# Second-batch row sums by VectorE's accumulated output, with moved spreads, transposes and takes

**Profiler page.** How to read it: one execution, slowest core, us unless ns; L and a number is a source line. 1 busy time by engine, 2 the same in 40 slices (tenths; PEclk the granted TensorE clock), 3 DMA queues, 4 the chain that set the end, 5 groups by cost and what they waited for, 6 DMA issues and landing times.

```text
span 963.3 us, 11749 instructions
## 1 busy us (share of the span) xinstructions
PE 928.2 (96%) x4856; PEld 433.0 (45%) x4856; DVE 519.7 (54%) x940; ACT 243.4 (25%) x164; POOL 129.6 (13%) x146
## 2 busy tenths in 40 slices
PE   0999999999999999999999999999999999999998
PEld 0445545444444444444444444444444444444443
DVE  5778783868889896928346351515335152431111
ACT  3866767434443221302011101101010010100000
POOL 0000000451000000033323313031130302000000
PEclk9999999999999999999999999999999999999999
DMA  7997887996477522147786755536465554432110
GB/s 293 400 335 262 301 292 246 316 417 261 142 167 179 125 82 50 45 164 225 189 208 212 217 159 184 140 136 161 129 171 141 181 131 129 89 76 74 46 44 33
DMA packets 129688, 172.27 MB, mean 179 GB/s; under 512 B 76144, under 2 KB 78192, under 8 KB 123376
## 3 DMA queue, kind: packets, MB, share of 16 engines
q1 hardware_dynamic: 64272, 123.49, 39.8%
q0 software_dynamic: 7296, 33.56, 10.0%
q10 hardware_dynamic: 58080, 14.68, 8.4%
HBM read 104.60 MB, written 50.33 MB: 161 GB/s over the span
## 4 chain that ended last, share of the span: by engine, by line
PE 86%; DVE 6%; ACT 3%; DMA 3%; issue 2%; SPq 0%; DVEq 0%; ACTq 0%
PE acc L1152 23%; PE acc L1150 23%; PE acc L1151 23%; PE acc L1114 14%; DMA x_scratch<-resid 2%; ACT full L459 1%; DMA W<-in_x 1%; DVE W L701 1%; PE tpA L1084 1%; DVE scratch L801 1%; PE tpB L1084 1%; DVE bn L723 1%; DVE resid L719 1%; PE psC L1107 1%; ACT W L504 1%
## 5 line engine op out<-in xcount | busy, mean ns | idle before, releaser
L1150 PE MATMUL acc<-W,yT 128*128 128x512 f16 x1024 | 388.1, 379 | 0.0
L1151 PE MATMUL acc<-W,yT 128*128 128x512 f16 x1024 | 388.1, 379 | 0.0
L1152 PE MATMUL acc<-W,yT 128*128 128x512 f16 x1024 | 388.1, 379 | 0.0
L1114 PE MATMUL acc<-W 128*128 128x512 f16 x1024 | 230.0, 381 | 0.8 <-ACT W L476 0.8
L1019 DVE SCALAR_TENSOR_TENSOR resid<-acc,drv,resid 128x512 f32<-128x512 f32 x64 | 48.1, 752 | 299.6 <-PE acc L1152 298.8
L1152 PEld LDWEIGHTS acc<-W,yT 128*128 128x128 f16 x1024 | 100.2, 98 | 120.8
L1151 PEld LDWEIGHTS acc<-W,yT 128*128 128x128 f16 x1024 | 100.2, 98 | 120.6
L1150 PEld LDWEIGHTS acc<-W,yT 128*128 128x128 f16 x1024 | 100.2, 98 | 120.5
L1114 PEld LDWEIGHTS acc<-W 128*128 128x128 f16 x1024 | 98.1, 98 | 118.8 <-issue 6.7
L459 ACT ACTIVATE full<-yT,par,drv 128x2048 int16<-128x2048 f32 x32 | 66.7, 2091 | 20.6 <-DVE W L701 13.1
L526 ACT ACTIVATE rows<-full,small 128x2048 f16<-128x2048 f32 x6 | 23.2, 3868 | 189.3 <-DMA yT<-rows 137.1
(11 more groups left out here) (136 smaller groups left out, 587.8 us busy)
## 6 DMA issues: line engine op xcount, KB each, us to landing
yT<-in_ctx SPq DMA_DIRECT2D x32, 1024.0 KB, 8.7
W<-in_x SPq DMA_DIRECT2D x16, 1024.0 KB, 11.0
x_scratch<-resid SPq DMA_DIRECT2D x64, 256.0 KB, 5.3
resid<-x_scratch SPq DMA_DIRECT2D x64, 256.0 KB, 4.1
out<-resid SPq DMA_DIRECT2D x64, 256.0 KB, 2.5
full<-x_scratch SPq DMA_DIRECT2D x6, 1024.0 KB, 7.5
scratch<-in_x POOLq DMA_DIRECT2D x24, 256.0 KB, 3.6
scratch<-x_scratch SPq DMA_DIRECT2D x6, 1024.0 KB, 6.9
```

What stands on the lines that cost most here:

```text
L1114: last = nc.tensor.matmul(acc[i][:, :], u1T_rows(s // NC, r, None)[:, t * P:(t + 1) * P], u2[:, s % 2, t, :], start=(t == 0), stop=(t == T ...
L1150: nc.tensor.matmul(acc[bank][:, :], yh, wh, start=(t == 0), stop=False)
L1151: nc.tensor.matmul(acc[bank][:, :], yh, wl, start=False, stop=False)
L1152: last = nc.tensor.matmul(acc[bank][:, :], yl, wh, start=False, stop=(t == T - 1))
```

**Timings so far.**

- time, median of 3 runs: 964.02 us (963.83 to 964.43)
- the profiled execution's own time, its span: 965.11 us, 963.3 us
- TensorE matmuls busy: 928.2 us (96%)
- VectorE busy, ScalarE busy: 519.7 us (54%), 243.4 us (25%)
- granted TensorE clock: full in every slice
- TensorE, VectorE busy from 200 to 250 us: 48.23 us, 38.93 us
- TensorE, VectorE busy from 300 to 350 us: 50.00 us, 46.68 us
- one take of x (line 695), 128x2048: 0.75 us, 16 of them

**Computes.**

```python
def fake_quant(x, scale, zp):
    q = jnp.clip(jnp.round(x / scale + zp), 0.0, 255.0)
    return (q - zp) * scale

# x, ctx_4096: (2, 1024, 2048) and (2, 2048, 2048), fp32
x = x + jnp.matmul(fake_quant(_layernorm(x), s1, z1), fake_quant(ctx_4096, s2, z2))
w = _block_dequantize_3bit(weight_q3, weight_norm).reshape(2048, 2048)
x = x + jnp.einsum('bsi,oi->bso', _layernorm(x), w) + bias
```

**Change tried.**

`take_x` of the second batch's tiles becomes a scalar_tensor_tensor with an accumulated output, which leaves the row sums in `rowsum`, and the second batch's row-sum matmuls, their copy and their waits are removed. The spread stays behind the second product of a slice except in slices 4 and 5, where it stands behind the first. The two x transposes of half 7 stand behind products 0 and 1 (before: 0 and 2). In halves 4 to 6 ScalarE rounds and VectorE takes the second ctx piece ahead of the x tile.

```diff
@@ -158,7 +158,7 @@
         tp = [tpA, tpB]
         psC = stack.enter_context(nc.psum_tensor("psC", [P, N], fp32))
         tpW = stack.enter_context(nc.psum_tensor("tpW", [P, 2 * N], fp16))
-        sums = tpW[:, 0:2 * NT].bitcast(fp32)
+        sums = tpW[:, 0:2 * RT].bitcast(fp32)
 
         par_loaded = sem("par_loaded")
         bias_loaded = sem("bias_loaded")
@@ -584,13 +584,15 @@
                     if h in (4, 5, 6, 7):
                         transposed_x(h, 0, 1)
                     if h in (4, 5, 6):
+                        round_ctx(h + 2, 1)
                         round_x(h + 1, 0)
                     if h in (4, 5, 6, 7):
                         transposed_x(h, 1, 1)
                     units = UNITS_AT.get(h, ())
                     if len(units) > 1 and j == 0:
                         weights_high(units[0], 0, units[0] * 2, wf)
-                    round_ctx(h + 2, 1)
+                    if h not in (4, 5, 6):
+                        round_ctx(h + 2, 1)
                     if len(units) > 1 and j == 1:
                         weights_high(units[0], 0, units[0] * 2, wf)
                     if s == B * NC - 2 and j == 1:
@@ -692,7 +694,11 @@
                 dve.wait_ge(x_rounded, m + 1)
                 if not (isinstance(m, int) and m < 2):
                     dve.wait_ge(u1T_done, m * 2 - 2)
-                TS(rows[:, slot], x_q, 255.0, c1, ALU.min, ALU.subtract).then_inc(u1_ready, 1)
+                if m < RT:
+                    TS(rows[:, slot], x_q, 255.0, c1, ALU.min, ALU.subtract).then_inc(u1_ready, 1)
+                else:
+                    STT(rows[:, slot], x_q, 255.0, c1.to_broadcast([P, D]), ALU.min, ALU.subtract,
+                        accum_out=rowsum[:, m:m + 1]).then_inc(u1_ready, 1)
 
             def take_ctx(vp, slot, s, q):
                 dve.wait_ge(ctx_rounded, vp * 2 + (slot + 1))
@@ -707,9 +713,9 @@
                     dve.wait_ge(low_rows_ready, 1)
                 STT(shift, shift, low_rows, shift_f, ALU.mult, ALU.subtract).then_inc(shift_ready, 1)
 
-            def row_sums(b):
-                dve.wait_ge(rowsum_done, RT * (b + 1))
-                nc.vector.tensor_copy(rowsum[:, RT * b:RT * (b + 1)], sums[:, RT * b:RT * (b + 1)]).then_inc(rowsum_ready, 1)
+            def row_sums():
+                dve.wait_ge(rowsum_done, RT)
+                nc.vector.tensor_copy(rowsum[:, 0:RT], sums).then_inc(rowsum_ready, 1)
 
             def finish_x1(h, i, s):
                 dve.wait_ge(spread_ready, s + 1)
@@ -909,7 +915,7 @@
             take_x(4, 1)
             finish_x1(3, 2, 1)
             finish_x1(3, 3, 1)
-            row_sums(0)
+            row_sums()
             dve.wait_ge(normsall_loaded, 16)
             nc.vector.tensor_reduce(out=amax, in_=norms_all, axis=AX.X, op=ALU.max,
                                     apply_absolute_value=True).then_inc(amax_ready, 1)
@@ -918,8 +924,6 @@
                 shift_low(s)
                 if s == WPREP:
                     weights_words(0)
-                if s == NC + 1:
-                    row_sums(1)
 
                 def step(j):
                     h = j + 2 * s
@@ -938,9 +942,12 @@
                         if h == 7:
                             weights_in(0)
                         finish_x1(h, 1, s)
+                        if h in (4, 5, 6):
+                            take_ctx(h + 2, 1, s + 1, j * 2 + 1)
                         if pair:
                             take_x(pair, 0)
-                        take_ctx(h + 2, 1, s + 1, j * 2 + 1)
+                        if h not in (4, 5, 6):
+                            take_ctx(h + 2, 1, s + 1, j * 2 + 1)
                         if part:
                             x_partial(part, 1)
                         finish_x1(h, 2, s)
@@ -1003,7 +1010,8 @@
 
                 for j in range(2):
                     step(j)
-            dve.wait_ge(rowsum_ready, B)
+            dve.wait_ge(rowsum_ready, 1)
+            dve.wait_ge(u1_ready, NT)
             TS(rowadd[:, :], rowsum[:, :], kd1, s12d2, ALU.add, ALU.mult).then_inc(rowadd_link, 1)
             dve.wait_ge(rowadd_link, 1)
             dve.wait_ge(bias0_loaded, 16)
@@ -1116,10 +1124,9 @@
                 if ts[-1] == T - 1:
                     last.then_inc(acc_ready, 1)
 
-            def sum_rows(s, r):
-                b = s // NC
+            def sum_rows(r):
                 for t in range(T):
-                    last = nc.tensor.matmul(sums[:, bass.ds(RT * b + r, 1)], u1T_rows(b, r, None)[:, t * P:(t + 1) * P],
+                    last = nc.tensor.matmul(sums[:, r:r + 1], u1T_rows(0, r, None)[:, t * P:(t + 1) * P],
                                             ones_h[:, 0:1], start=(t == 0), stop=(t == T - 1))
                 last.then_inc(rowsum_done, 1)
 
@@ -1134,13 +1141,10 @@
                 if not (isinstance(h, int) and h == 0):
                     pe.wait_ge(tile_done, h * I + (i + 1 - I))
                 slices1(i, s, j * I + i, range(T))
-                if (j, i) == (0, 1 if s < WPREP else 0):
+                if (j, i) == (0, 0 if s in (4, 5) else 1):
                     spread_columns(s)
-                if (s, j, i) == (NC, 0, 1):
-                    pe.wait_ge(word_link, 4)
-                    sum_rows(s, 0)
-                if s % NC == 0 and (s, j, i) != (NC, 0, 0):
-                    sum_rows(s, j * I + i)
+                if s == 0:
+                    sum_rows(j * I + i)
 
             def product2(k, bank, i, c):
                 pe.wait_ge(tile_done, k + (1 - I))
@@ -1166,7 +1170,7 @@
                         pe.wait_ge(u1T_ready, 2 * i + 2)
                     slices1(i, 0, i, range(4 * q, 4 * q + 4))
             for i in range(2):
-                sum_rows(0, i)
+                sum_rows(i)
             transpose_x(1, 1)
             product1(0, 2, 0, 0)
             spread_columns(0)
@@ -1205,11 +1209,12 @@
                         product1(h, i, s, j)
                         if s == B * NC - 1 and (j, i) == (1, 0):
                             pe.wait_ge(spread_ready, B * NC)
-                            pe.wait_ge(rowsum_ready, B)
                             pe.wait_ge(word_link, 4)
                             transpose_weights(1)
-                        if h in (4, 5, 6, 7) and i % 2 == 0:
+                        if h in (4, 5, 6) and i % 2 == 0:
                             transpose_x(h, i // 2)
+                        if h == 7 and i < 2:
+                            transpose_x(h, i)
 
                 for j in range(2):
                     step(j)
```

**Predicted.** TensorE, busy 96% of the span, was taken as the bound: 3.2 + 1.6 + 3.6 = 8.4 us off gives 955.6 us; a new wait for VectorE's cast takes part back, so 960.3 us likeliest, range 956.3 to 964.0 us.

**After the run.** New time over old: 0.9984, so close to no change.

The changed kernel takes 962.52 us, the median of 20 runs (961.76 to 964.70), against 964.40 us (963.35 to 966.53, 20 runs) for the kernel before: a ratio of 0.9984, 95% interval 0.9978 to 0.9990, or 1.9 us less. The profiled execution took 963.77 us with a span of 961.9 us; that of the kernel before took 965.11 us with a span of 963.3 us, so the two profiles show 1.4 us of difference.

What follows compares the result with a forecast made beforehand.

Steps and rivals of the forecast that it cites:

- what VectorE takes back: Before the second weight transposes: the cast moves only with VectorE's chain, 2 to 4 us earlier; a new wait takes the rest.
- TensorE time counts only while VectorE keeps up: Whole kernel: TensorE time removed, including 3.2 us of second-batch row sums, counts only while VectorE's work feeding it keeps up.
- The wait of 1.63 us before the first weight transposes goes: First weight transposes: with the last x transposes one product earlier, their 1.63 us wait should go.
- The spreads of slices 6 and 7 need not wait: Spreads of slices 6 and 7: one product later, their waits of 1.77 and 1.85 us for VectorE need not occur.
- A new wait before the second weight transposes takes the rest: Second weight transposes: TensorE waits there for whatever part of its gain the cast's 2 to 4 us does not cover.
- The slack before: Second weight transposes before the change: they began at 281.03 us, the cast ended at 280.76 us, leaving 0.27 us.
- The cast comes 2 to 4 us earlier: VectorE's cast for the second weight transposes: 2 to 4 us earlier, through slice 4's column sums and earlier residual x loads.
- the loads of x for the residual: Behind the x transposes: these loads begin up to one product earlier, and VectorE's chain follows them.
- The longer takes fall in a stretch where VectorE has gaps: Eight second-batch takes of x: 2.4 us each against 0.75 us, some 13 us more on VectorE, where it has gaps.
- the clock behind the new wait: Behind the new wait before the second weight transposes: the prediction has no term for a lower clock.

**Why the prediction was right in its main path and wrong in its size.**

The main cause of the 1.9 us is that the last x transposes moved one product earlier and the ctx pieces were taken first, so that the chain of work through VectorE that starts at slice 4 and ends in the cast for the second weight transposes started 2.08 us earlier (168.96 against 171.04 us; 1.63 us from the transposes, 0.41 us from a shorter wait for the last ctx piece of slice 3). The 0.41 us belong to this execution: the wait was 0.49 us in place of 0.90 us, but 1.07 and 1.10 us in two kernels that are alike up to there. A kernel with these two moves alone took 961.06 us, 3.3 us less than the kernel before. The other two parts, row sums on VectorE and later spreads, give no time on top: with them the gain falls to 1.9 us, and without the moves they cost 4.7 us (968.99 us).

The prediction put the time at 960.3 us, 3.7 us under the 964.02 us from which it worked and 4.1 us under the 964.40 us measured beside the change. The term it mis-sized is what VectorE takes back: how far the cast comes forward and what the wait for it costs.

- *TensorE time counts only while VectorE keeps up.* Right. From slice 4 to slice 7 the chain needed 95.15 us before and 94.86 us after, although the 3.2 us of row sums were gone from TensorE. In three pairs of kernels with the two moves that differ only in the row sums' place, taking them off TensorE brought 0.8 us (962.52 against 963.34 us), brought 0.2 us with the second weight transposes one product later (964.52 against 964.68 us), and cost 2.6 us with the spreads as before (963.67 against 961.06 us); in none did it bring the 3.2 us.
- *The wait of 1.63 us before the first weight transposes goes.* Right: they began at 161.24 us without a wait, against 163.29 us.
- *The spreads of slices 6 and 7 need not wait.* Wrong. They waited 0.38 and 1.83 us, and slice 5, which had not waited, 0.66 us. TensorE came earlier by what it had saved and met the same VectorE chain. With the spreads put back, the changed kernel waited 4.93 us at them and none before the second transposes: the move shifts a wait.
- *A new wait before the second weight transposes takes the rest.* Right: 1.49 + 0.95 us, for VectorE's copy and cast. The slack before was misread as 0.27 us: the four matmuls at 281.03 us need the copy, and the first that need the cast, which ended at 280.76 us, began at 281.47 us, so the slack was 0.71 us.
- *The cast comes 2 to 4 us earlier.* It came 2.37 us earlier, at the low end, while 960.3 us needs the high end. Beyond the wait that went, the lead was to come from the loads of x for the residual, which were to begin up to one product earlier. This step failed: they did begin 3.71 us earlier (158.27 against 161.98 us), but GpSimd's first addition behind them began at 177.05 us against 177.00 us, as it waited for the first product's stored result to be read back; that transfer was issued 2.07 us earlier (168.47 against 170.54 us), but by this wait it ended no earlier. The DMA share from 160 to 200 us was 0.96 against 0.90, and from 200 to 220 us it was 1.03 in both, where VectorE waited 7.6 us in place of 4.5 us to empty accumulators into buffers that, by the code, have to be stored first. That the full DMA engines held the chain is read from these rows; no run changed their traffic to show it.
- *The longer takes fall in a stretch where VectorE has gaps.* Wrong for one of them. The take took 2.28 us plus 0.08 us for reading the accumulator, close to the 2.4 us estimated, but it lies ahead of the ctx take that TensorE's column sums of slice 3 need. With the ctx piece first that wait was 0.49, 1.07 and 1.10 us in three kernels with the row sums on VectorE, against none in three with them on TensorE. Without the ctx piece first it grew from 0.90 to 2.76 us.
- *Put at nothing: the clock behind the new wait.* After it the granted clock was 0.81 and 0.76 in two windows of 4 us, and each of three groups of eight transposes took 0.85 us in place of 0.45 us, 1.2 us in all. The transposes of the cast's data began 3.03 us earlier than before, the product behind them 1.81 us and the second product 1.37 us, so 1.66 us were lost there in the profiled execution. Runs of the changed kernel with a mean clock of 1.000 had a median of 962.09 us, those with 0.998 a median of 963.75 us.

Why the time cannot simply be had back by giving VectorE one more product: with the second weight transposes one product later the wait there went and the second product began 4.94 us earlier, but the third weight transposes then waited 3.43 us for VectorE's next cast, and the kernel took 964.52 us. The next handover from VectorE to TensorE is nearly without slack too: in the changed kernel the third cast ended at 323.14 us and TensorE used it at 323.32 us.

**What to carry to other kernels.**

Where a busy engine meets another engine's chain at several places with no slack, follow that chain from its start to each meeting point and price a change by how far the chain's start moves; here work removed from the busy engine mostly became a wait. Look also at what else the chain passes through: an earlier start need not carry through a stretch where the DMA engines are full. When work is moved to the other engine, look at what stands behind it in that engine's order, not at its total of idle time. And price each new wait of TensorE with the slower matmuls behind it: here 1.66 us behind a wait of 2.44 us.

**What the runs showed of the hardware.**

- A wait of 1.49 and 0.95 us with four matmuls between them was followed by the lower clock in the profiled execution, and one of 1.83 us before it at 264 us was not. Eight of the 20 runs of the changed kernel had a mean clock of 0.998, three of 0.999 and nine of 1.000.
- The scalar_tensor_tensor with accumulated output took 2.28 us for 128x2048 fp16 from int16, three times the 0.75 us of the tensor_scalar that it replaced, and the accumulator came out in an instruction of its own of 0.08 us. The Trainium skill, "VectorE: DVE Perf Modes", section "Two Vector instructions with no wait between them", says that an operation which also writes out its accumulator is two instructions, a main one and a read; the trace agrees, with eight such pairs.
- Sixteen 128x1 matmuls took 0.40 us from the first to the next product's start, 25 ns each, so the eight removed groups were worth 3.2 us of TensorE; of the program's time their removal brought 0.8 us at most.
- From 200 to 220 us the DMA engines were full (a share of 1.03) at 416 GB/s before and 413 GB/s after the change.
